# Second landing buffer for the query weights, another order in the first units, and a last mixing in halves, in a fused transformer step on one Trainium2 core

## The chip, the cores and the metric

One core of a Trainium2 chip (trn2) runs the whole program in one launch. The metric is the device time of one execution in microseconds; lower is better. Before the change it is 645.16 us, the median of three runs (643.43 to 646.09).

## The reference

Three blocks follow each other on `x` (2 sequences of 64 tokens, width 512): a cross-attention to a context of 1024 tokens of width 256, a Mamba-2 layer with a mixture of 8 experts, and a self-attention with a mixture of 32 experts. Each takes the layer norm of x and adds its result. The change touches the first block alone:

```python
def xattn(text, vision, mask, Wq, Wk, Wv, Wo):     # 16 heads of 128, 8 key/value heads
    q = (text @ Wq).reshape(B, T, 16, 128).transpose(0, 2, 1, 3)
    k = (vision @ Wk).reshape(B, 1024, 8, 128).transpose(0, 2, 1, 3)
    v = (vision @ Wv).reshape(B, 1024, 8, 128).transpose(0, 2, 1, 3)
    k, v = jnp.repeat(k, 2, axis=1), jnp.repeat(v, 2, axis=1)
    scores = jnp.einsum('bhtd,bhsd->bhts', q, k) / sqrt(128)
    attn = softmax(where(mask, scores, -inf))
    out = jnp.einsum('bhts,bhsd->bhtd', attn, v)
    return out.transpose(0, 2, 1, 3).reshape(B, T, 2048) @ Wo

x = x + xattn(layernorm(x), ctx_1024, mask, Wq, Wk, Wv, Wo)
x = x + mamba_and_experts(layernorm(x))
x = x + attention_and_experts(layernorm(x))
```

## The kernel before

The engines' programs are written out by hand, with semaphores between them; each engine and each DMA queue works strictly in its written order. A value in full precision goes to TensorE (PE) as two parts in a reduced format: ScalarE (ACT) copies the "high" part, VectorE (DVE) subtracts it from the value and gets the "low" part, and `mm3` (lines 469 to 471) makes one product of three matmuls.

**The cross-attention.** Instead of making keys and values, the kernel folds Wk into the query: for each of the eight key/value heads j (a pair of query heads) it makes q from the weights of j (`x_q`), transposes it (`x_qT`), and multiplies it with Wk of j (`x_qproj`), so that scores are taken against the context itself (`x_score`). After the softmax (`x_max` on DVE, `x_exp` on ACT, `x_recip` on DVE, `x_scale` on ACT) the probabilities are transposed (`x_probT` on PE, `x_pT_high` and `x_pT` as high and low) and mixed with the context (`x_mix`); then Wv and Wo of j follow (`x_value`, `x_out`). The work is cut into 8 units: unit u takes pair of heads u // 2 ("two j") for sequence u % 2, and has two parts g = 0, 1. Units 0 and 1 are written out singly; units 2 to 7 run through `x_unit(u)`, which each engine has in its own version. In `x_unit(u)` for u = 2 to 5, PE makes the scores of g = 0, half the mixing of unit u-1, the scores of g = 1, the other half of that mixing, and then `x_q(u + 2)`, the query of a later pair.

**The query weights.** Wq and Wk of one j are 1280 columns (640 KB). They land in the tile `qk_sb`, from which `qk_high(j)` on ACT makes `qkh` (line 1141) and `qk_low(j)` on DVE makes `qkl` (line 1543, the line of all low parts). `qkl` lies in the same memory as `qk_sb`: the low part is made in place. So the weights of the next j may be loaded only when the matmuls that read `qkl` are through, and SP's queue waits for that (`qp_ready`) ahead of each load:

```python
for u in range(2, UNITS_X):
    sp.wait_ge(LO["vo"], u - 1)
    load(vo_sb[:], vo[u - 1], L["vo"])
    if u + 2 < XKV:
        sp.wait_ge(qp_ready, u + 2)
        load(qk_sb[:], qk[u + 2], L["qk"])
```

j = 0 and 1 are used in full precision straight from `qk_sb` (`x_q_full`, `x_qproj_full`). `vo_sb` takes Wv and Wo of j in the same manner.

**Shared memory.** The ring of 8 slots (128 x 2048 each) carries the weights of all later stages. In the cross-attention its slots 4 to 7 hold probabilities and context parts, and slots 0 to 3 receive `in_w`, the first weights of the Mamba layer, which nobody reads before the last unit. The mask is loaded by ACT's own DMA queue; SP's queue issues all other loads. The accumulator of the block is `ACC`.

**The end.** After unit 7, PE runs `x_mix(7, 0)` and `x_mix(7, 1)`, of 24 matmuls each, both of which need all of the transposed probabilities; then the last two j's values and outputs. `wo_done` counts up when the block's output is complete.

Of the kernel before, what the change touches and what calls it, by code (L numbers as in the profile page):

```python
# [24 lines left out]
P = 128  # L25
B, S, D = 2, 64, 512
# [5 lines left out]
PAIR = 2  # L32
# [90 lines left out]
def build(nc, x, mask, ctx, ctxT, qk, vo, vecs, rows, rope, in_w, out_w, w1, w2, wkv, wq, wo, gu, dn, out):  # L123
    stack = ExitStack()
    with stack:
        def sem(name):
            return stack.enter_context(nc.semaphore(name))
# [119 lines left out]
        ACC = PS[:, 0, :]  # L247
        x_scores = [PS[:, 1:3, :].rearrange("p a n -> p (a n)"), PS[:, 3:5, :].rearrange("p a n -> p (a n)")]

        def x_qp(j):  # L250
            return PS[:, 2 if j == 2 else 4, :]

# [5 lines left out]
        def x_co(u, kc=None):  # L258

            if kc is None:  # L260
                return PS[:, 5, :]
            if u == UNITS_X - 1:
                return PS[:, 5 + kc, 0:256]
            return PS[:, 5, kc * 256:(kc + 1) * 256]

        x_ma, x_mb = PS[:, 7, 0:256], PS[:, 7, 256:512]


        L = {n: sem("ld_" + n) for n in ("x", "qk", "vo", "mask", "cT0", "cT0b", "cT1", "cx0", "cx1", "vec", "row", "rope", "bc", "out")}
# [57 lines left out]
        def _(sp):  # L327
            def load(dst, src, s):
                sp.dma_start(dst, src).then_inc(s, 16)

            def ring_load(c, src, lap=None, free=None):
# [4 lines left out]
                n = src.shape[-1]  # L336
                sp.dma_start(ring[:, slot, 0:n], src).then_inc(ring_loaded[slot], 16)

            load(xt[:], x, L["x"])
            load(qk_sb[:], qk[0], L["qk"])  # L340
            for n in range(2):
                load(cT[:, 0, :, n * 512:(n + 1) * 512], ctxT[:, 0, :, n * 512:(n + 1) * 512], L["cT0" if n == 0 else "cT0b"])
            load(cx[:, 0], ctx[:, 0], L["cx0"])

            sp.wait_ge(qp_ready, 1)
            load(qk_sb[:], qk[1], L["qk"])
            load(cT[:, 1], ctxT[:, 1], L["cT1"])
            sp.wait_ge(qp_ready, 2)
            load(qk_sb[:], qk[2], L["qk"])
            load(cx[:, 1], ctx[:, 1], L["cx1"])  # L350
            load(vo_sb[:], vo[0], L["vo"])
            load(row[:], rows.to_broadcast([P, ROWS]), L["row"])
# [6 lines left out]
                load(bc_w[rows_, TAPS:TAPS + 2], vecs[0:DS, V_CB + XC + c:V_CB + XC + c + 2], L["bc"])  # L359
            stream = [in_w[k] for k in range(KD)]  # L360
            stream += [w1[0], w1[1], w1[2], w2[0], w1[3], w2[1]]
            sp.wait_ge(qp_ready, 3)
            load(qk_sb[:], qk[3], L["qk"])
            for c in range(4):
                ring_load(c, stream[c])
            for u in range(2, UNITS_X):
                sp.wait_ge(LO["vo"], u - 1)
                load(vo_sb[:], vo[u - 1], L["vo"])
                if u + 2 < XKV:
                    sp.wait_ge(qp_ready, u + 2)  # L370
                    load(qk_sb[:], qk[u + 2], L["qk"])
            sp.wait_ge(LO["vo"], XKV - 1)
            load(vo_sb[:], vo[XKV - 1], L["vo"])

# [88 lines left out]
        def _(pe):  # L463
# [54 lines left out]

            def x_q_full(j):

                pe.wait_ge(L["qk"], 16 * j + 16)
                for h in range(2):
                    for k in range(KD):
                        if j == 0 and h == 0 and k % 2 == 0:
                            pe.wait_ge(nT_first, 1 + k // 2)
                        w = qk_sb[:, k * 256 + h * P:k * 256 + (h + 1) * P]
                        i = mm(x_ma[:, h * P:(h + 1) * P], w, nT[:, k, :], start=(k == 0), stop=(k == KD - 1))
                i.then_inc(q0_ready, 1)

            def x_qproj_full(j):  # L530

                pe.wait_ge(q0_copied, j + 1)
                for kc in range(KC):
                    w = slice(KD * 256 + kc * P, KD * 256 + (kc + 1) * P)
                    i = mm(x_qp(j)[:, kc * 256:(kc + 1) * 256].rearrange("p (b h q) -> p b h q", b=B, h=2), qk_sb[:, w],
                           q_sb[:].rearrange("p (h b q) -> p b h q", b=B, h=2), start=True, stop=True)
                i.then_inc(qp_ready, 1)

# [42 lines left out]
            def x_mix(u, kc):  # L581

                b = u % B
                if kc == 0:
                    if u < B:
                        pe.wait_ge(LO["cx"], 2 * b + 2)
                    pe.wait_ge(pT_copied, u * 4 + 4)
                w = slice(kc * P, (kc + 1) * P)
                for s in range(SC):
                    i = mm3(x_co(u, kc).rearrange("p (g q) -> p g q", g=PAIR), (cxh[:, b, s, w], cxl[:, b, s, w]),  # L590
                            (pTh[:, s], pTl[:, s]), start=(s == 0), stop=(s == SC - 1))
                if kc or u == UNITS_X - 1:
                    i.then_inc(co_ready, 1)

            def rows_of_head(a):
# [93 lines left out]
            x_probT(1, 1)  # L689
            for u in range(2, UNITS_X):  # L690
                x_unit(u)
            x_mix(UNITS_X - 1, 0)
            x_mix(UNITS_X - 1, 1)
            pe.wait_ge(LO["vo"], XKV)
            pe.wait_ge(coT_copied, UNITS_X)
            last = [(qkh, qkl), (voh, vol)]
# [398 lines left out]
        def _(act):  # L1095
# [40 lines left out]
                nc.scalar.copy(high[:, k, 0:DI], ring[:, C_IN + k, 0:DI]).then_inc(H["in"], 1)  # L1136

            def qk_high(j):
                act.wait_ge(L["qk"], j * 16 + 16)
                act.wait_ge(qp_ready, j)  # L1140
                nc.scalar.copy(qkh[:], qk_sb[:]).then_inc(H["qk"], 1)  # L1141

            def vo_high(j):
                act.wait_ge(L["vo"], j * 16 + 16)
# [71 lines left out]
            cT_high(0, 1)  # L1216
            x_qp_high(0)
            nT_high(1, 0, 4, nT)
            x_exp(0, 0)
            x_qp_high(1)  # L1220
            x_scale(0, 0)
            x_pT_high(0, 0)
            cT_high(1, 0)
            cT_high(1, 1)
            qk_high(2)
            x_softmax(0, 1)
            x_q_copy(2, x_ma)
            cx_high(0, 0)
            x_pT_high(0, 1)
            x_qT_high(2)  # L1230
            cx_high(0, 1)
            x_exp(1, 0)
            x_qp_high(2)
            x_scale(1, 0)
            x_exp(1, 1)
            qk_high(3)
            x_scale(1, 1)
            x_coT_high(0)
            x_q_copy(3)
            x_pT_high(1, 0)  # L1240
# [257 lines left out]
        def _(dve):  # L1498
# [98 lines left out]

            def qk_low(j):
                dve.wait_ge(H["qk"], j - 1)
                low(qkl[:], qk_sb[:], qkh[:]).then_inc(LO["qk"], 1)  # L1600

            def vo_low(j):
                dve.wait_ge(H["vo"], j + 1)
# [511 lines left out]
```

## Time and profile before

| | |
|---|---|
| median of 3 runs | 645.16 us (643.43 to 646.09) |
| profiled execution | 641.99 us, of which the span of the trace is 640.3 us |
| PE busy | 610.9 us (95%) |
| PE weight load busy | 497.6 us (78%) |
| DVE busy | 511.0 us (80%) |
| ACT busy | 434.7 us (68%) |
| DMA | 160.61 MB, 251 GB/s over the span |
| chain that ended last | PE 76%, DVE 11%, DMA 5%, ACT 4%, issue 3% |
| mean granted clock of TensorE | 0.992 of full |

The cross-attention takes the first 180.95 us of the span. Starts are in us from the span's start. A matmul's record is longer than the distance to the next one, since matmuls are pipelined; the distance is what it costs. A row's part in square brackets is the idle time of the engine ahead of it and what ended that.

### The profile page before, as it was taken

What the parts mean: (1) busy time and instruction counts of PE and PEld (TensorE: products, weight loads), DVE (VectorE), ACT (ScalarE), POOL (GpSimd) and SP (SyncE); (2) the same over time, 40 slices, a digit from 0 to 9 for tenths busy, and PEclk for the clock granted to TensorE, in tenths of its full rate; (3) what the DMA queues carried; (4) which work ended last, traced back from release to release, by engine and by line L of the source; (5) the groups of instructions that cost most, each with busy time, mean ns of one, the idle gap of its engine ahead of it and who ended that gap; (6) DMA issues with size and microseconds to landing.
All of it is one profiled execution on the core that took longest, in us unless ns stands there. A gap on an engine that the chain in (4) does not pass through costs nothing.

```text
span 640.3 us, 8979 instructions
## 1 busy us (share of the span) xinstructions
PE 610.9 (95%) x3142; PEld 497.6 (78%) x3142; DVE 511.0 (80%) x713; ACT 434.7 (68%) x556; POOL 11.6 (2%) x24
## 2 busy tenths in 40 slices
PE   8778988989899999999999999999999999999998
PEld 7667877878788578888888888767665788888886
DVE  5655544555679799999999998798876899999996
ACT  3755554565737598888888886556466778778774
POOL 1000000000040000000000000000000000000000
PEclk9999988999999999999999999999999999999999
DMA  7572112200194389999999999886744799999990
GB/s 308 189 302 85 35 49 82 83 30 28 69 378 175 128 332 362 348 354 353 355 357 348 362 353 350 299 287 238 244 151 165 270 356 370 354 376 368 343 370 30
DMA packets 26667, 160.61 MB, mean 251 GB/s; under 512 B 3344, under 2 KB 3472, under 8 KB 10768
## 3 DMA queue, kind: packets, MB, share of 16 engines
q1 hardware_dynamic: 26496, 159.99, 66.8%
q8 instruction: 17, 0.28, 0.2%
q10 hardware_dynamic: 144, 0.26, 0.1%
q14 instruction: 10, 0.08, 0.0%
HBM read 159.97 MB, written 0.26 MB: 250 GB/s over the span
## 4 chain that ended last, share of the span: by engine, by line
PE 76%; DVE 11%; DMA 5%; ACT 4%; issue 3%; SPq 0%; POOL 0%; DVEq 0%; POOLq 0%; ACTq 0%
PE PS L469 19%; PE PS L471 18%; PE PS L470 18%; DMA qk_sb<-in_qk 4%; PE PS L979 4%; DVE ring_low L1543 3%; PE PS L878 2%; PE PS L916 2%; DVE qkl L1543 2%; PE PS L578 1%; PE PS L492 1%; PE PS L1054 1%; PE PS L751 1%; DVE vol L1543 1%; ACT qkh L1141 1%
## 5 line engine op out<-in xcount | busy, mean ns | idle before, releaser
L1543 DVE TENSOR_TENSOR ring_low<-ring,high 128x2048 fp32r<-128x2048 f32 (+1 forms) x139 | 278.3, 2020 | 4.4 <-ACT high L1110 3.4
L1110 ACT CAST high<-ring 128x2048 fp32r<-128x2048 f32 (+1 forms) x137 | 230.7, 1712 | 13.3 <-PE PS L471 6.6
L469 PE MATMUL PS<-high,nTl 128*128 128x512 f32 x296 | 116.5, 394 | 0.5 <-DVE ring_low L1543 0.5
L471 PE MATMUL PS<-ring_low,nTh 128*128 128x512 f32 x296 | 115.5, 390 | 0.0
L470 PE MATMUL PS<-high,nTh 128*128 128x512 f32 x296 | 115.2, 389 | 0.0
L469 PE MATMUL PS<-high,hTl 128*128 128x512 f32 x182 | 76.5, 420 | 0.0
L471 PE MATMUL PS<-ring_low,hTh 128*128 128x512 f32 x182 | 71.6, 394 | 0.0
L470 PE MATMUL PS<-high,hTh 128*128 128x512 f32 x182 | 71.3, 392 | 0.0
L469 PEld LDWEIGHTS PS<-high,nTl 128*128 128x128 f32 x296 | 55.6, 188 | 12.5 <-DVE ring_low L1543 0.7
L471 PEld LDWEIGHTS PS<-ring_low,nTh 128*128 128x128 f32 x296 | 55.6, 188 | 11.7
L470 PEld LDWEIGHTS PS<-high,nTh 128*128 128x128 f32 x296 | 55.6, 188 | 11.3
L471 PEld LDWEIGHTS PS<-ring_low,hTh 128*128 128x128 f32 x182 | 34.2, 188 | 7.7
L470 PEld LDWEIGHTS PS<-high,hTh 128*128 128x128 f32 x182 | 34.4, 189 | 5.5
L1375 ACT ACTIVATE h_silu<-PS,rs 128x512 f32<-128x512 f32 x32 | 22.0, 689 | 24.5 <-PE PS L471 24.5
L469 PEld LDWEIGHTS PS<-high,hTl 128*128 128x128 f32 x182 | 34.2, 188 | 5.1
L469 PE MATMUL PS<-ring_low,cxl 128*128 128x256 f32 x128 | 36.5, 285 | 1.6 <-DVE ring_low L1543 1.4
L470 PE MATMUL PS<-ring_low 128*128 128x256 f32 x128 | 36.2, 283 | 0.0
L471 PE MATMUL PS<-ring_low 128*128 128x256 f32 x128 | 36.2, 283 | 0.0
L1543 DVE TENSOR_TENSOR hTl<-PS,hTh 128x256 fp32r<-128x256 f32 (+1 forms) x65 | 35.7, 550 | 0.3 <-ACT hTh L1358 0.2
L1565 DVE CUSTOM_DVE_ANT_0 pr<-PS,spare 128x1024 f32<-128x1024 f32 x16 | 19.5, 1220 | 20.3 <-issue 20.2
L1486 ACT ACTIVATE h_silu<-PS,rs 128x256 f32<-128x256 f32 x33 | 15.6, 473 | 29.6 <-PE PS L471 29.5
L1543 DVE TENSOR_TENSOR ring_low<-PS,ring_low 128x512 fp32r<-128x512 f32 x32 | 20.6, 685 | 13.5 <-ACT ring_low L1157 13.4
(317 smaller groups left out, 997.3 us busy)
## 6 DMA issues: line engine op xcount, KB each, us to landing
ring<-in_w SPq DMA_DIRECT2D x64, 1024.0 KB, 4.8
ring<-in_gu SPq DMA_DIRECT2D x33, 1024.0 KB, 6.9
ring<-in_dn SPq DMA_DIRECT2D x33, 512.0 KB, 6.5
ring<-in_wq SPq DMA_DIRECT2D x8, 1024.0 KB, 4.8
ring<-in_wo SPq DMA_DIRECT2D x8, 1024.0 KB, 4.8
qk_sb<-in_qk SPq DMA_DIRECT2D x8, 640.0 KB, 4.9
vo_sb<-in_vo SPq DMA_DIRECT2D x8, 640.0 KB, 3.9
ring<-in_in_w SPq DMA_DIRECT2D x4, 1024.0 KB, 9.7
```

The lines of the kernel that those rows point to most:

```text
L469: mm(dst, sl, mh, start=start, stop=False, **kw)
L470: mm(dst, sh, mh, start=False, stop=False, **kw)
L471: return mm(dst, sh, ml, start=False, stop=stop, **kw)
L492: mm(bank[:, 0:P], ident[:], ident[:], start=True, stop=True)
L878: i = nc.tensor.transpose(PS[:, 3 + par, c * P:(c + 1) * P], h_act[:, par, c * P:(c + 1) * P], ident[:])
L916: i = mm(PS[:, bank, :], nT[:, k, :], ring[:, c % SLOTS, k * 512:(k + 1) * 512], start=(k == 0), stop=(k == KD - 1))
L979: i = mm(ACC, aoT[:, u % 2, c, :], ring[:, c0 % SLOTS, c * D:(c + 1) * D], start=(u == 0 and c == 0), stop=(u == UNITS - 1 and c == 3), sk ...
L1110: nc.scalar.copy(high[:, c % HIGHS, 0:n], ring[:, c % SLOTS, 0:n]).then_inc(hi_ready, 1)
L1375: act_fn(h_silu[:, par, :], PS[:, 1 + par, :], ACT.Silu, scale=rs[:, 2:3]).then_inc(silu_ready, 1)
L1486: act_fn(h_silu[:, par, 0:FF2], PS[:, 1 + par, 0:FF2], ACT.Silu, scale=rs[:, 2:3]).then_inc(gsilu_ready, 1)
L1543: return V.tensor_tensor(dst, src, hi.bitcast(F32), ALU.subtract)
L1565: V.tensor_tensor_reduce(out=pr[:, g, :], in0=x_scores[g], in1=madd[:, u % B, :], scale=1.0, scalar=2 * MASKED, op0=ALU.add, op1=ALU.max, ...
```

## The change

Query weights land in two places: j = 0 and 2 in `qk_sb`, all others in the first 1280 columns of the ring's slot 3 (`qk_raw`, with a semaphore `qk1` of its own). Slot 3 is not in `qkl`'s memory, so a load into it waits only until `qk_low` of the weights before is through (`LO["qk"]`). The fourth load of `in_w` moves from ahead of the units to behind the last use of slot 3. At the start SP loads the weights of j = 1 and the part of `ctxT` for sequence 1 ahead of `cx`. On ACT and DVE the order of the first two units changes. The last mixing is split by context chunks: first chunks 0 to 3 of both output halves, which need only the first part of each transposition, then chunks 4 to 7; its output goes to PSUM banks 3 and 4 in place of 5 and 6.

```diff
+        def qk_raw(j):
+            return qk_sb[:] if j in (0, 2) else ring[:, 3, 0:QKW]
+        def qk_landed(j):
+            return (L["qk"], 16 + 8 * j) if j in (0, 2) else (L["qk1"], 16 * max(1, j - 1))
...
             if u == UNITS_X - 1:
-                return PS[:, 5 + kc, 0:256]
+                return PS[:, 3 + kc, 0:256]
...
-            load(qk_sb[:], qk[0], L["qk"])
+            qk_load(0)
             for n in range(2):
                 load(cT[:, 0, :, n * 512:(n + 1) * 512], ctxT[:, 0, :, n * 512:(n + 1) * 512], L["cT0" if n == 0 else "cT0b"])
+            qk_load(1)
+            load(cT[:, 1], ctxT[:, 1], L["cT1"])
+            sp.wait_ge(qp_ready, 1)
+            qk_load(2)
             load(cx[:, 0], ctx[:, 0], L["cx0"])
-
-            sp.wait_ge(qp_ready, 1)
-            load(qk_sb[:], qk[1], L["qk"])
-            load(cT[:, 1], ctxT[:, 1], L["cT1"])
             sp.wait_ge(qp_ready, 2)
-            load(qk_sb[:], qk[2], L["qk"])
+            qk_load(3)
...
-            sp.wait_ge(qp_ready, 3)
-            load(qk_sb[:], qk[3], L["qk"])
-            for c in range(4):
+            for c in range(3):
                 ring_load(c, stream[c])
             for u in range(2, UNITS_X):
+                if u + 2 <= XKV:
+                    sp.wait_ge(LO["qk"], u)
+                if u + 2 < XKV:
+                    qk_load(u + 2)
+                elif u + 2 == XKV:
+                    ring_load(3, stream[3])
                 sp.wait_ge(LO["vo"], u - 1)
                 load(vo_sb[:], vo[u - 1], L["vo"])
-                if u + 2 < XKV:
-                    sp.wait_ge(qp_ready, u + 2)
-                    load(qk_sb[:], qk[u + 2], L["qk"])
...
-            x_mix(UNITS_X - 1, 0)
-            x_mix(UNITS_X - 1, 1)
+            pe.wait_ge(s_max, UNITS_X * PAIR)
+            for half in range(2):
+                pe.wait_ge(pT_copied, UNITS_X * 4 - 1 + half)
+                for kc in range(KC):
+                    part = slice(kc * P, (kc + 1) * P)
+                    for c in range(half * 4, half * 4 + 4):
+                        i = mm3(x_co(UNITS_X - 1, kc).rearrange("p (g q) -> p g q", g=PAIR),
+                                (cxh[:, B - 1, c, part], cxl[:, B - 1, c, part]), (pTh[:, c], pTl[:, c]),
+                                start=(c == 0), stop=(c == SC - 1))
+                    if half:
+                        i.then_inc(co_ready, 1)
...
             x_qp_high(0)
             nT_high(1, 0, 4, nT)
-            x_exp(0, 0)
+            x_softmax(0, 0)
             x_qp_high(1)
-            x_scale(0, 0)
-            x_pT_high(0, 0)
             cT_high(1, 0)
             cT_high(1, 1)
+            x_pT_high(0, 0)
             qk_high(2)
-            x_softmax(0, 1)
+            x_exp(0, 1)
+            cx_high(0, 0)
+            x_scale(0, 1)
             x_q_copy(2, x_ma)
-            cx_high(0, 0)
             x_pT_high(0, 1)
             x_qT_high(2)
+            x_exp(1, 0)
             cx_high(0, 1)
-            x_exp(1, 0)
             x_qp_high(2)
+            qk_high(3)
             x_scale(1, 0)
-            x_exp(1, 1)
-            qk_high(3)
-            x_scale(1, 1)
+            x_softmax(1, 1)
...
             x_qp_(1)
-            x_pT(0, 0)
             cT_low(1, 0)
+            cT_low(1, 1)
             x_max(0, 1)
-            cT_low(1, 1)
             qk_low(2)
             x_recip(0, 1)
+            x_pT(0, 0)
```

The order of SP's DMA issues from the last start-up load to unit 4's, before (`qk_sb<-in_qk` is a query weight, `vo_sb<-in_vo` a value weight, `ring<-in_in_w` the Mamba layer's first weights; the semaphore behind "waits" is what the queue stands for):

```order
L329 DMA bc_w<-in_vecs 64x2
L329 DMA qk_sb<-in_qk 128x1280 [waits qp_ready]
L337 DMA ring<-in_in_w 128x2048 x4
L329 DMA vo_sb<-in_vo 128x1280 [waits lo_vo]
L329 DMA qk_sb<-in_qk 128x1280 [waits qp_ready]
L329 DMA vo_sb<-in_vo 128x1280 [waits lo_vo]
L329 DMA qk_sb<-in_qk 128x1280 [waits qp_ready]
```

and of the change:

```order
L337 DMA bc_w<-in_vecs 64x2
L345 DMA ring<-in_in_w 128x2048 x3
L337 DMA ring<-in_qk 128x1280 [waits lo_qk]
L337 DMA vo_sb<-in_vo 128x1280 [waits lo_vo]
L337 DMA ring<-in_qk 128x1280 [waits lo_qk]
L337 DMA vo_sb<-in_vo 128x1280 [waits lo_vo]
L337 DMA ring<-in_qk 128x1280 [waits lo_qk]
```

The query weight of a unit now stands ahead of the value weight of that unit, waits for a low part of the unit before, and one load of `in_w` has left this place.

ACT's instructions from the first softmax to the third (units 0 and 1), before (`pr,xsum<-pr,nbias` is the exp, `pr<-pr,xval` the scaling, `qph<-PS` the high part of a folded query, `high<-cT` and `ring_low<-cx` those of the context, `ring_low<-PS` that of the transposed probabilities):

```order
L1175 ACTIVATE pr,xsum<-pr,nbias 128x1024 [waits nb_ready]
L1197 CAST qph<-PS 128x512 [waits qp_ready]
L1181 ACTIVATE pr<-pr,xval 128x1024 [waits x_dve]
L1157 CAST ring_low<-PS 128x4x128 [waits pT_ready] x2
L1208 CAST high<-cT 128x2x512 [waits ld_cT1] x2
L1141 CAST qkh<-qk_sb 128x1280 [waits qp_ready,ld_qk]
L1175 ACTIVATE pr,xsum<-pr,nbias 128x1024 [waits nb_ready]
L1181 ACTIVATE pr<-pr,xval 128x1024 [waits x_dve]
L1189 COPY q_sb<-PS 128x256 [waits q_ready]
L1213 CAST ring_low<-cx 128x1024 [waits ld_cx0]
```

and of the change:

```order
L1196 ACTIVATE pr,xsum<-pr,nbias 128x1024 [waits nb_ready]
L1202 ACTIVATE pr<-pr,xval 128x1024 [waits x_dve]
L1218 CAST qph<-PS 128x512 [waits qp_ready]
L1229 CAST high<-cT 128x2x512 [waits ld_cT1] x2
L1178 CAST ring_low<-PS 128x4x128 [waits pT_ready] x2
L1162 CAST qkh<-qk_sb 128x1280 [waits qp_ready,ld_qk]
L1196 ACTIVATE pr,xsum<-pr,nbias 128x1024 [waits nb_ready]
L1234 CAST ring_low<-cx 128x1024 [waits ld_cx0]
L1202 ACTIVATE pr<-pr,xval 128x1024 [waits x_dve]
L1210 COPY q_sb<-PS 128x256 [waits q_ready]
```

The scaling now precedes the high part of the folded query, the context's high parts precede those of the probabilities, and a context part fills the place between exp and scaling.

## Rows read from the trace of the kernel before

**Rows 1.** Windows by stage: start-up and units 0-1, units 2 to 5, units 6-7, the rest.
```profile
core 0: us, PE busy (x) PEld busy (x) DVE busy (x) ACT busy (x) POOL busy (x), PEclk, DMA share, GB/s
0.00:53.10 53.10, 44.10 (x256) 37.53 (x256) 32.22 (x59) 30.64 (x43) 2.64 (x18) 0.97 0.63 241
53.10:73.81 20.71, 17.62 (x117) 15.85 (x117) 10.84 (x24) 11.44 (x17) 0.00 (x0) 1.00 0.17 64
73.81:95.69 21.88, 19.32 (x122) 17.68 (x121) 10.85 (x22) 11.44 (x17) 0.00 (x0) 0.92 0.17 61
95.69:117.91 22.22, 19.47 (x122) 17.77 (x121) 10.85 (x23) 11.43 (x17) 0.00 (x0) 0.92 0.17 60
117.91:138.13 20.22, 17.89 (x122) 16.21 (x121) 10.75 (x22) 11.33 (x17) 0.00 (x0) 1.00 0.17 66
138.13:180.95 42.82, 39.69 (x272) 36.00 (x271) 25.03 (x50) 24.75 (x37) 4.74 (x3) 1.00 0.23 78
180.95:640.30 459.35, 452.82 (x2142) 356.56 (x2141) 410.45 (x517) 333.65 (x408) 4.27 (x4) 1.00 0.81 303
```

**Rows 2.** PE's waits from 53.1 to 138.1 us, in total: all of them.
```profile
PE PS L469 <- DVE qkl L1543: 10.6, 4, 3.0
```

**Rows 3.** Timeline of PE: the first matmul of `x_q(4)` to `x_q(7)`.
```profile
64.96 0.36 PE L469 MATMUL PS<-qkh,nTl 128*128 128x256 f32 x1 [2.97 <-DVE qkl L1543]
...
86.25 0.35 PE L469 MATMUL PS<-qkh,nTl 128*128 128x256 f32 x1 [2.56 <-DVE qkl L1543]
...
107.61 0.36 PE L469 MATMUL PS<-qkh,nTl 128*128 128x256 f32 x1 [2.75 <-DVE qkl L1543]
...
130.08 0.35 PE L469 MATMUL PS<-qkh,nTl 128*128 128x256 f32 x1 [2.29 <-DVE qkl L1543]
```

**Rows 4.** The chain that ended last, in unit 2 (start, us, what).
```profile
56.91 5.10 DMA qk_sb<-in_qk
62.03 1.27 ACT qkh L1141
63.32 1.50 DVE qkl L1543
```

**Rows 5.** Timeline of DVE in unit 2: maximum of part g = 1, and its bias.
```profile
59.16 1.22 DVE L1565 CUSTOM_DVE_ANT_0 pr<-PS,spare 128x1024 f32<-128x1024 f32 x1 [2.33 <-issue]
...
60.42 0.15 DVE L1568 TENSOR_SCALAR nbias<-xmax 128x1 f32<-128x1 f32 x1
```

**Rows 6.** Window with the second stretch of lower clock.
```profile
87.00:92.00 5.00, 5.00 (x26) 4.53 (x25) 1.41 (x3) 2.16 (x4) 0.00 (x0) 0.66 0.00 0
```

**Rows 7.** Timeline of PE, waits in units 0 and 1.
```profile
19.94 1.09 PE L578 MATMUL PS<-ident,pr 128*128 128x128 f32 x8 [1.72 <-ACT pr L1181]
...
27.84 0.39 PE L469 MATMUL PS<-qkh,nTl 128*128 128x256 f32 x1 [0.67 <-DVE qkl L1543]
...
41.76 0.38 PE L469 MATMUL PS<-qkh,nTl 128*128 128x256 f32 x1 [0.88 <-DVE qkl L1543]
...
44.55 1.06 PE L578 MATMUL PS<-ident,pr 128*128 128x128 f32 x8 [1.10 <-DVE coTl L1543]
...
47.27 1.94 PE L578 MATMUL PS<-ident,pr 128*128 128x128 f32 x8 [1.43 <-DVE ring_low L1543]
```

**Rows 8.** Timeline of ACT: the scaling of unit 0, part 0.
```profile
18.74 1.15 ACT L1181 ACTIVATE pr<-pr,xval 128x1024 f32<-128x1024 f32 x1
```

**Rows 9.** The mask's one transfer, its reader on DVE, and the first maximum.
```profile
DMA to landing us min/median/max: 7.8/7.8/7.8
...
12.26 1.22 DVE L1669 TENSOR_SCALAR spare<-spare 128x2048 f32<-128x2048 uint8 x1
...
14.57 1.23 DVE L1565 CUSTOM_DVE_ANT_0 pr<-PS,spare 128x1024 f32<-128x1024 f32 x1
```

**Rows 10.** ACT's DMA queue from 9 to 10 us: packets, MB, share of 16 engines.
```profile
q10 hardware_dynamic: 40, 0.08, 21.0%
```

**Rows 11.** Timeline of PE: the first matmul of the last mixing.
```profile
170.13 0.38 PE L469 MATMUL PS<-ring_low,cxl 128*128 128x256 f32 x1 [1.45 <-DVE ring_low L1543]
```

More of the change, by code:

```diff
@@ L262, in x_co @@
             if u == UNITS_X - 1:
-                return PS[:, 5 + kc, 0:256]
+                return PS[:, 3 + kc, 0:256]
             return PS[:, 5, kc * 256:(kc + 1) * 256]
         x_ma, x_mb = PS[:, 7, 0:256], PS[:, 7, 256:512]
-        L = {n: sem("ld_" + n) for n in ("x", "qk", "vo", "mask", "cT0", "cT0b", "cT1", "cx0", "cx1", "vec", "row", "rope", "bc", "out")}
+        L = {n: sem("ld_" + n) for n in ("x", "qk", "vo", "mask", "qk1", "cT0", "cT0b", "cT1", "cx0", "cx1", "vec", "row", "rope", "bc", "out")}
         ring_loaded = [sem(f"ring_loaded{i}") for i in range(SLOTS)]
@@ L337, in ring_load, with qk_load @@
                 sp.dma_start(ring[:, slot, 0:n], src).then_inc(ring_loaded[slot], 16)
+            def qk_load(j):
+                load(qk_raw(j), qk[j], qk_landed(j)[0])
             load(xt[:], x, L["x"])
-            load(qk_sb[:], qk[0], L["qk"])
+            qk_load(0)
             for n in range(2):
                 load(cT[:, 0, :, n * 512:(n + 1) * 512], ctxT[:, 0, :, n * 512:(n + 1) * 512], L["cT0" if n == 0 else "cT0b"])
+            qk_load(1)
+            load(cT[:, 1], ctxT[:, 1], L["cT1"])
+            sp.wait_ge(qp_ready, 1)
+            qk_load(2)
             load(cx[:, 0], ctx[:, 0], L["cx0"])
-            sp.wait_ge(qp_ready, 1)
-            load(qk_sb[:], qk[1], L["qk"])
-            load(cT[:, 1], ctxT[:, 1], L["cT1"])
             sp.wait_ge(qp_ready, 2)
-            load(qk_sb[:], qk[2], L["qk"])
+            qk_load(3)
             load(cx[:, 1], ctx[:, 1], L["cx1"])
@@ L519, in x_q_full @@
             def x_q_full(j):
-                pe.wait_ge(L["qk"], 16 * j + 16)
+                pe.wait_ge(*qk_landed(j))
                 for h in range(2):
@@ L525, in x_q_full @@
                             pe.wait_ge(nT_first, 1 + k // 2)
-                        w = qk_sb[:, k * 256 + h * P:k * 256 + (h + 1) * P]
+                        w = qk_raw(j)[:, k * 256 + h * P:k * 256 + (h + 1) * P]
                         i = mm(x_ma[:, h * P:(h + 1) * P], w, nT[:, k, :], start=(k == 0), stop=(k == KD - 1))
@@ L534, in x_qproj_full @@
                     w = slice(KD * 256 + kc * P, KD * 256 + (kc + 1) * P)
-                    i = mm(x_qp(j)[:, kc * 256:(kc + 1) * 256].rearrange("p (b h q) -> p b h q", b=B, h=2), qk_sb[:, w],
+                    i = mm(x_qp(j)[:, kc * 256:(kc + 1) * 256].rearrange("p (b h q) -> p b h q", b=B, h=2), qk_raw(j)[:, w],
                            q_sb[:].rearrange("p (h b q) -> p b h q", b=B, h=2), start=True, stop=True)
@@ L591, in x_mix @@
                             (pTh[:, s], pTl[:, s]), start=(s == 0), stop=(s == SC - 1))
-                if kc or u == UNITS_X - 1:
+                if kc:
                     i.then_inc(co_ready, 1)
@@ L1138, in qk_high @@
             def qk_high(j):
-                act.wait_ge(L["qk"], j * 16 + 16)
+                act.wait_ge(*qk_landed(j))
                 act.wait_ge(qp_ready, j)
-                nc.scalar.copy(qkh[:], qk_sb[:]).then_inc(H["qk"], 1)
+                nc.scalar.copy(qkh[:], qk_raw(j)).then_inc(H["qk"], 1)
             def vo_high(j):
@@ L1599, in qk_low @@
                 dve.wait_ge(H["qk"], j - 1)
-                low(qkl[:], qk_sb[:], qkh[:]).then_inc(LO["qk"], 1)
+                low(qkl[:], qk_raw(j), qkh[:]).then_inc(LO["qk"], 1)
             def vo_low(j):
```

## The prediction

> **What bounds the kernel now.** I read the windows by stage first, then PE's waits, then the chain that ended last, then the timelines around each wait. PE is busy 95% of the span, so a gain must be time in which PE stands, or works at a lower clock. From 180.95 us on, nothing is changed: the last window [rows 1] holds 459.35 us in which PE is busy for 452.82 at clock 1.00. The first 180.95 us are the place. Units 2 to 5 take 20.71, 21.88, 22.22 and 20.22 us [rows 1]. In all four together PE has a single kind of wait: four times, 10.6 us in total, for the low part of the query weights [rows 2]. The timeline shows them at the first matmul of `x_q`: 2.97, 2.56, 2.75 and 2.29 us [rows 3]. The chain tells what stands behind: the load of the weights takes 5.10 us from issue to landing, then ACT makes the high part in 1.27 and DVE the low part in 1.50 [rows 4]. The load starts at 56.91, far into the unit that needs it, since the landing place is also that of `qkl`. Both middle units also have a mean granted clock of 0.92, and the start-up window 0.97 [rows 1].
>
> How long is such a unit if PE neither waits nor slows down? Length, less the wait, less (1 - clock) times the length: 20.71 - 2.97 = 17.74; 21.88 - 2.56 - 1.75 = 17.57; 22.22 - 2.75 - 1.78 = 17.69; 20.22 - 2.29 = 17.93. Four stretches agree within 0.4 us, so this is PE's own work, and ACT and DVE, each busy for some 11 of it [rows 1], have room.
>
> **Part 1, the landing place in the ring.** A load into slot 3 waits for the low part of the weights before. That of j = 3 is made around 41 us (its reader starts at 41.76 [rows 7]), so the weights of j = 4 are issued there and not at 56.91, and land some 5 us later, ahead of ACT's need by over 10 us. In later units the issue comes right behind `x_q(u + 1)`'s low part, about 14 us ahead of its use in a unit of 17.7, against 5.10 for the load: 9 us are left if a transfer is late. The value weight's load keeps its condition and is not held up: the `lo_qk` wait that now stands ahead of it is met in the unit before.
>
> What is late next? In unit 2 the maximum of part 1 starts at 59.16 when the scores are there; its bias starts at 60.42 [rows 5], so the low part of the weights could start at about 60.5 and end, 1.5 later, at 62.0. PE meanwhile runs half the mixing. Its last matmul before the wait ended at 64.96 - 2.97 = 61.99. So in even units PE still waits some 0.1 to 0.4 us, in odd units (0.7 us of `x_value` more on PE) nothing. New waits: 2 x 0.25 = 0.5. **Gain of the waits: 10.6 - 0.5 = 10.1 us.** Ends: 8.6, if 0.5 is lost in each unit, to 11 (the pipeline's drain at each wait goes too).
>
> One load of `in_w` moves behind the last use of slot 3, to around unit 6. Its reader is at the end of the block, tens of us later; the DMA share there is 0.17 to 0.23 [rows 1]. Nothing.
>
> **Part 2, the clock.** Three stretches run at the lower level: the window 87 to 92 us has a mean clock of 0.66 [rows 6], full speed (2.4 GHz) and half (1.2 GHz) mixed, which costs 0.34 x 5.0 = 1.7 us. Two lie in units 3 and 4: 1.75 + 1.78 = 3.5 us; one is in the start window: 0.03 x 53.1 = 1.6 us [rows 1]. Each follows PE's waits: 2.56 us at 86.25 and 2.75 us at 107.61 [rows 3], and 0.88, 1.10 and 1.43 in a row at 41.76 to 47.27 [rows 7]. But 2.97 at 64.96 and 2.29 at 130.08 had no fall after them (clock 1.00 in units 2 and 5). With the waits gone I expect the falls to go: **5.1 us**, ends 0 and 5.1. The Trainium skill says the same in the page "TensorE: Matmul & The Clock Gate", Part 1: the clock is gated down when PE has been idle and released by sustained activity. By that rule alone the 5.1 us come back whole.
>
> **Part 3, the order of units 0 and 1.** PE's waits there are 1.72, 0.67, 0.88, 1.10 and 1.43 us [rows 7]. (a) The first scaling ran at 18.74 [rows 8], behind the high part of the folded query; now it runs ahead of it, and the weights of j = 1 have landed before PE asks. The scaling, and with it the transposition that PE waits 1.72 for, can start up to 1.0 us sooner; the next scores wait for the folded query, up to 0.5 later than without the move, but its weights too are there 0.5 sooner. I take 0.9 at the next maximum, between 0.4 and 1.4. (b) `cT_low(1, 1)` ahead of the maximum: 0.67 goes to some 0.4, gain 0.3. (c) `qk_high(3)` and the exp of unit 1 come earlier, the weights are there: 0.88 goes. (d) The context's mixing output is then split sooner, since ACT is no longer late with unit 1's last scaling: 1.10 goes to 0.2. The last, 1.43, is a pair of high and low parts between two transpositions that the change leaves. **Sum 0.9 + 0.3 + 0.9 + 0.9 = 3.0 us**, ends 1.5 and 4.
>
> What speaks against this part is the mask. It goes through ACT's queue and lands 7.8 us after its issue; DVE reads it at 12.26 without a wait, for 1.22 us, and the first maximum, which needs it, starts at 14.57 when the scores are there [rows 9]. SP's queue now carries 0.64 MB more beside it. From 9 to 10 us ACT's queue moved 0.08 MB in a share of 21.0% [rows 10], so the two queues are served in turn, and the engines together move 0.08 / 0.21 = 0.38 MB a us. Served in turn, the mask is hardly later: cost 0. Behind all of the 0.64 MB it is 1.7 us later, 13.96 at the latest, its reader ends at 15.2 and the maximum loses 0.6. I take 0.2. The Trainium skill has a rule that speaks against the change here ("DMA: Bandwidth & Descriptors", section "Queues, rings and completion order"): a transfer's semaphore moves only behind every earlier write of that DMA engine, over all its queues. By it the late end holds and the sum loses 0.6 in place of 0.2.
>
> **Part 4, the last mixing.** PE waits 1.45 us for the low parts [rows 11]. The first half now needs one low part less, 0.6 us on DVE; against it both outputs end close together, so that their high and low parts no longer lie beside matmuls. **0.5 us**, ends -0.5 and 1.0. The matmuls are the same 48.
>
> **Sum.** 10.1 + 5.1 + 3.0 - 0.2 + 0.5 = 18.5 us. Against the profiled execution, 641.99, that is 623.5. The median of the runs shown, 645.16, stands 3.2 above it; from there it is 626.7. Between the two I forecast **625.0 us**.
>
> **The rivals.**
> - *Forecast, 0.60*: 619 to 628.
> - *The clock does not come back, 0.22.* For it: falls after waits of only 1.1 and 1.43 us near 47 [rows 7], one of which stays, and two waits without a fall. Gain 13.5 to 16: 628 to 632 with the median's offset.
> - *Another wait takes the place, 0.12.* ACT and DVE gain no time for the chain maximum, exp, reciprocal, scaling, transposition, high and low part; if a unit of 17.7 us gets 1.5 us of it, 6 us are lost: 631. Against it: in rows 2 no such wait appears, though with PE's stop of 2.5 us the chain had that much more time; this is what I can't exclude.
> - *The loads come no earlier, 0.02.* SP's queue is in order; if the value weight's wait held up the next query weight, parts 1 and 2 would give nothing and 3.4 us would remain: 641.
> - *Something behind the block gives it back, 0.02.* The later weights are requested by semaphores of this block and move with it, so I see no fixed time; otherwise 645.
> - *Slower, 0.02*: the clock. Where PE now works on end, the lower level could come in each part of each unit. At 1.7 us a stretch [rows 6], 16 of them cost 27 us in place of 5.1, and with 13.5 gained the time is 641.99 - 13.5 + 22.1 = 650.6. It decides from 11 stretches on. Against it: the 459 us with PE busy on end have clock 1.00 [rows 1].
>
> **How the numbers follow.** 0.5% is 3.2 us, about what a measurement of this kernel can tell from no change. All cases but the last three lie more than that below 645.16; of those the first (641) is just faster. Faster 0.95, same 0.03, slower 0.02. The range: at the low end the profile's own 623.5 less some 4 for the upper ends of parts 1, 3 and 4, about 619; at the high end 626.7 plus the 5.1 of the clock, 632, which also holds the case of the other wait.
>
> **What would show it.** In the changed profile PE's wait for `qkl` in units 2 to 5 should be under 0.5 us each, their lengths 17.6 to 18.0, and `qkh` on ACT should have no DMA wait ahead of it. The clock of each window should be 1.00. The maximum of unit 2 should start near 48.5 instead of 53.10, and the block should end near 162 instead of 180.95. Wrong would be: units above 18.5 us with a wait for `pr`, `ring_low` or `coTl` in place of `qkl`; a clock below 0.97 in any window; or a window behind the block longer than 460 us.

## The result and the profile after

The change takes 624.55 us, the median of four runs (624.26 to 624.74), against 644.64 us before (four runs, 643.43 to 646.09): a ratio of 0.9687, 95% interval 0.9665 to 0.9709. The forecast was 625.0 us, 619 to 632. The profiled execution of the change took 624.74 us with a span of 623.0.

The windows of the change by the same stages as in [rows 1] (start-up and units 0 and 1, units 2 to 5 one by one, units 6 and 7 to the end of the block, the rest); the bounds are again the starts of the units' first maximum on DVE:

```profile
core 0: us, PE busy (x) PEld busy (x) DVE busy (x) ACT busy (x) POOL busy (x), PEclk, DMA share, GB/s
0.00:49.41 49.41, 42.99 (x256) 37.34 (x256) 32.01 (x58) 30.66 (x44) 2.65 (x18) 1.00 0.69 252
49.41:67.35 17.94, 17.62 (x116) 15.87 (x117) 10.86 (x24) 11.13 (x17) 0.00 (x0) 1.00 0.22 74
67.35:85.31 17.96, 17.86 (x122) 16.18 (x121) 10.76 (x23) 11.34 (x17) 0.00 (x0) 1.00 0.25 74
85.31:103.45 18.14, 17.96 (x122) 16.25 (x121) 10.85 (x22) 11.44 (x17) 0.00 (x0) 1.00 0.24 73
103.45:121.41 17.96, 17.86 (x122) 16.18 (x121) 10.76 (x22) 11.34 (x17) 0.00 (x0) 1.00 0.26 96
121.41:163.50 42.09, 39.44 (x270) 35.82 (x269) 25.02 (x50) 24.74 (x37) 4.52 (x3) 1.00 0.22 76
163.50:623.00 459.50, 453.03 (x2143) 356.76 (x2142) 410.63 (x517) 333.69 (x408) 4.49 (x4) 1.00 0.81 303
```

Each of units 2 to 5 now takes 17.9 to 18.1 us, where they took 20.2 to 22.2. The clock column is 1.00 in every window. From the first instruction on DVE behind the block (163.75 us, before the change 180.99) to the end of the span it is 459.25 us, where it was 459.31: nothing is given back.

PE's waits from the start to 165 us in the change (engine and line, what it waited for: total, times, longest):

```profile
PE PS L590 <- ACT pr L1202: 2.4, 3, 1.1
PE PS L504 <- POOL ident L435: 1.6, 1, 1.6
PE PS L590 <- DVE ring_low L1563: 1.4, 1, 1.4
PE PS L481 <- DVE cxl L1563: 1.3, 2, 0.7
PE PS L481 <- DVE ring_low L1563: 0.9, 1, 0.9
PE PS L481 <- DVE coTl L1563: 0.5, 1, 0.5
PE PS L547 <- DVE q_sb L1692: 0.5, 1, 0.5
PE PS L481 <- DVE qkl L1563: 0.2, 1, 0.2
```

The row for `qkl` was 10.6 us in units 2 to 5 alone [rows 2]; what is left in it, 0.2 us, belongs to `x_q(2)` in unit 0. The timelines of unit 2 show how it now goes. On ACT the high part of the query weights has no wait for its load ahead of it:

```profile
53.18 1.15 ACT L1202 ACTIVATE pr<-pr,xval 128x1024 f32<-128x1024 f32 x1 [1.08 <-DVE xval L1595]
54.24 1.25 ACT L1162 CAST qkh<-ring 128x1280 fp32r<-128x1280 f32 x1
```

On DVE their low part follows right behind the bias of the second maximum:

```profile
56.74 0.15 DVE L1588 TENSOR_SCALAR nbias<-xmax 128x1 f32<-128x1 f32 x1
56.81 1.48 DVE L1563 TENSOR_TENSOR qkl<-ring,qkh 128x1280 fp32r<-128x1280 f32 x1
```

On PE this is the end of the half mixing and the start of `x_q(4)`:

```profile
58.02 0.28 PE L483 MATMUL PS<-ring_low 128*128 128x256 f32 x1
...
58.44 0.36 PE L481 MATMUL PS<-qkh,nTl 128*128 128x256 f32 x1
58.63 0.28 PE L482 MATMUL PS<-qkh,nTh 128*128 128x256 f32 x1
```

Matmuls of this width follow each other at 0.12 us; from 58.02 to 58.44 it is 0.42. So the new wait of an even unit is 0.30 us. It has no row among the waits, since the record of the matmul ahead of it lasts 0.28 us and covers most of it. In unit 2 of the kernel before, `x_q(4)` starts at 64.96 [rows 3], and the matmul ahead of it is

```profile
61.71 0.28 PE L471 MATMUL PS<-ring_low 128*128 128x256 f32 x1
```

Counted in the same way, from start to start, that wait was 3.25 - 0.12 = 3.13 us.

### The profile page after: what moved, and what is told of

Read it like the earlier page. It is cut to its first block, busy times and chain, and to the rows that moved or that the text cites. A ratio compares the mean times of both kernels' runs of the same rounds, so it can differ in the third digit from the quotient of the medians.

```text
span 623.0 us, 8980 instructions
## 1 busy us (share of the span) xinstructions
PE 606.8 (97%) x3142; PEld 494.4 (79%) x3142; DVE 510.9 (82%) x713; ACT 434.3 (70%) x556; POOL 11.7 (2%) x24
## 4 chain that ended last, share of the span: by engine, by line
PE 85%; DVE 8%; ACT 4%; issue 2%; DMA 1%; POOL 0%; DVEq 0%; POOLq 0%; ACTq 0%
PE PS L481 22%; PE PS L483 21%; PE PS L482 21%; PE PS L1000 4%; PE PS L899 2%; DVE ring_low L1563 2%; PE PS L937 2%; PE PS L504 2%; PE PS L590 1%; PE PS L1075 1%; PE PS L772 1%; PE PS L973 1%; DMA vo_sb<-in_vo 1%; ACT pr L1196 1%; DVE cxl L1563 1%
## 5 line engine op out<-in xcount | busy, mean ns | idle before, releaser
L483 PEld LDWEIGHTS PS<-ring_low,nTh 128*128 128x128 f32 x296 | 55.6, 188 | 11.7
L1585 DVE CUSTOM_DVE_ANT_0 pr<-PS,spare 128x1024 f32<-128x1024 f32 x16 | 19.5, 1221 | 20.8 <-issue 20.7
L1196 ACT ACTIVATE pr<-pr,nbias 128x1024 f32<-128x1024 f32 x16 | 18.5, 1154 | 17.1 <-DVE nbias L1588 17.1
```

The lines of the kernel that those rows point to most:

```text
L483: return mm(dst, sh, ml, start=False, stop=stop, **kw)
L1585: V.tensor_tensor_reduce(out=pr[:, g, :], in0=x_scores[g], in1=madd[:, u % B, :], scale=1.0, scalar=2 * MASKED, op0=ALU.add, op1=ALU.max, ...
```

## The experiments

All times are medians of device time. Each set of experiments has executions of the kernel before on the same chip beside it: 644.68 us beside e1 to e4, 644.38 beside e5, e7, e8 and f1, 644.84 beside e9 and f6. The change itself stands at 623.83 us in the second set (e8) and at 624.84 in the third (e9). The first set has none, and e1 to e4 are compared with the 624.55 us of the result. Single stages are compared in the traces, between two marks, as the medians of the change alone differ by 1.0 us.

| run | what it is | us | ratio to before |
|---|---|---|---|
| e1_old_order | the change with the old order in units 0 and 1 | 628.10 | 0.9749 (0.9728 to 0.9770) |
| e2_whole_mix | the change with the last mixing whole | 625.41 | 0.9709 (0.9688 to 0.9729) |
| e3_late_issue | the change, loads into slot 3 issued late | 639.08 | 0.9923 (0.9902 to 0.9944) |
| e4_warm_before | before, matmuls in the waits | 641.93 | 0.9956 (0.9939 to 0.9973) |
| e5_start_loads | the change with the old start-up loads | 624.24 | 0.9687 (0.9662 to 0.9712) |
| e7_ring_alone | early loads into slot 3 from j = 3, nothing else | 629.92 | 0.9764 (0.9737 to 0.9791) |
| e8_after_again | the change | 623.83 | 0.9687 (0.9661 to 0.9713) |
| f1_banks | the change and two other PSUM banks in unit 1 | 622.88 | 0.9664 (0.9639 to 0.9689) |
| e9_after_third | the change | 624.84 | 0.9680 (0.9658 to 0.9701) |
| f6_banks_late_copy | f1 and a later cast | 622.35 | 0.9641 (0.9620 to 0.9661) |

**e3_late_issue: the place or the time of the load?**

```diff
+                sp.wait_ge(LO["vo"], u - 1)
+                load(vo_sb[:], vo[u - 1], L["vo"])
                 if u + 2 <= XKV:
-                    sp.wait_ge(LO["qk"], u)
+                    sp.wait_ge(qp_ready, u + 2)
                 if u + 2 < XKV:
                     qk_load(u + 2)
-                sp.wait_ge(LO["vo"], u - 1)
-                load(vo_sb[:], vo[u - 1], L["vo"])
```

> The change, but each load of query weights 4 to 7 into slot 3 is issued where it was issued before, behind the value weights and qp_ready. Theory A (the early issue is the gain, not the place): PE's wait for qkl is back, 2.3 to 3.0 us in each of units 2 to 5, and with it one to three stretches of lower clock; units 20.2 to 22.2 us, time 636 to 642. Rival (the place itself matters, since qkl is no longer made in place): units stay near 18 us, time near 625.

Measured: 639.08 us, 14.5 over the change and 5.6 under the kernel before. The order in the first units and the halves of the last mixing are still those of the change here. In units 2 to 5 PE waits for `qkl` again, as the row of its waits from 49 to 134 us says:

```profile
PE PS L481 <- DVE qkl L1563: 10.9, 4, 3.0
```

And two of the four windows of units 2 to 5 have a lower clock:

```profile
49.08:71.22 22.14, 19.04 (x116) 17.34 (x117) 10.84 (x24) 11.11 (x17) 0.00 (x0) 0.92 0.16 60
71.22:91.70 20.48, 17.91 (x122) 16.22 (x121) 10.76 (x23) 11.35 (x17) 0.00 (x0) 1.00 0.18 65
91.70:112.71 21.01, 17.97 (x122) 16.26 (x121) 10.84 (x22) 11.44 (x17) 0.00 (x0) 1.00 0.18 63
112.71:134.38 21.67, 19.30 (x122) 17.67 (x121) 10.85 (x22) 11.44 (x17) 0.00 (x0) 0.92 0.16 61
```

Those are the figures of the kernel before [rows 1], but this time units 2 and 5 are the slow ones, not 3 and 4. The place alone gives nothing in these units; it is what lets the load be issued early.

Since each unit has its fall of the clock in one of the two traces and not in the other, they give the price of a fall. The last column takes out what the waits for `qkl` themselves differ by, from start to start of the matmuls on both sides of each:

| unit | with the fall | without | difference | less the waits' difference |
|---|---|---|---|---|
| 2 | 22.14 (e3) | 20.71 (before) | 1.43 | 1.44 |
| 3 | 21.88 (before) | 20.48 (e3) | 1.40 | 1.38 |
| 4 | 22.22 (before) | 21.01 (e3) | 1.21 | 1.45 |
| 5 | 21.67 (e3) | 20.22 (before) | 1.45 | 1.38 |

A fall costs 1.4 us of a unit, not the 1.75 that the clock column alone would say.

**e4_warm_before: do the waits bring the clock down?**

```diff
                     pe.wait_ge(s_max, u * PAIR + 1)
+                    keep_warm(10, PS[:, 2, :])
                     x_q(PAIR * p + 2 + b, x_scores[0][:, 0:256])
```

> The kernel before, with ten idle-time matmuls of the identity (about 2.2 us) put ahead of x_q in units 2 to 5, where PE waits for qkl; the output is the same. Theory A (the waits bring the clock down): waits for qkl shrink from 10.6 to about 2 us, but the units take no longer and no shorter than 20.7 and 20.2 us in units 2 and 5; units 3 and 4 come down from 21.9 and 22.2 to 20.3 to 20.8, granted clock 1.00 in units 2 to 5, time 640 to 642 against 644.6. Rival (the clock falls have another cause): mean clock 0.92 stays in two units and the time is that of before or up to 1 us longer.

`keep_warm`, a helper of the kernel, multiplies the identity with itself and leaves its result unread. PE now has 2.4 us of such matmuls in each wait; what is left of the four waits for `qkl` is 2.7 us in total. Windows of units 2 to 5:

```profile
54.17:75.13 20.96, 19.87 (x136) 18.10 (x137) 10.85 (x23) 11.12 (x17) 0.00 (x0) 1.00 0.17 64
75.13:95.52 20.39, 20.15 (x142) 18.46 (x141) 10.75 (x22) 11.34 (x17) 0.00 (x0) 1.00 0.18 65
95.52:116.33 20.81, 20.22 (x142) 18.51 (x141) 10.85 (x23) 11.43 (x17) 0.00 (x0) 1.00 0.18 64
116.33:137.61 21.28, 20.14 (x142) 18.46 (x141) 10.75 (x22) 11.33 (x17) 0.00 (x0) 1.00 0.16 62
```

No stretch of lower clock is left in these units. Over eight executions the mean clock is 0.997 to 1.000, where eleven of the kernel before have 0.987 to 0.992, and the time is 2.75 us shorter. So it is PE's standing still that brings the clock down in units 2 to 5. Six of the eight executions have 0.997, one stretch somewhere; the waits of the start, which had one too, have no such matmuls here. The gain is smaller than the two falls: in this trace the four units take 83.4 us, where they took 85.0, and two falls at 1.4 are 2.8. The difference is in the loads, which took 5.35, 5.03, 5.27 and 5.93 us to land, 21.6 together, where the chain before has 5.10 in unit 2 [rows 4] and 20.1 in all four. Why they landed later was not tested. The expected 20.3 to 20.8 us held for units 3 and 4 (20.39 and 20.81); units 3 and 4 are 1.5 and 1.4 us shorter than before, which is the price of a fall found in e3. Unit 2 came out 0.26 us too long and unit 5 1.1, and their loads took 0.25 and 1.1 us longer than before.

**e1_old_order: the order in units 0 and 1.** The ScalarE and VectorE lists of the kernel before, all else as in the change.

```diff
-            x_softmax(0, 0)
+            x_exp(0, 0)
             x_qp_high(1)
+            x_scale(0, 0)
+            x_pT_high(0, 0)
             cT_high(1, 0)
             cT_high(1, 1)
-            x_pT_high(0, 0)
...
```

> The change with the order on ScalarE and VectorE in units 0 and 1 as before. Theory A (the order gives about 3 us, as predicted): the maximum of unit 2 starts 2.5 to 4 us later than in the change (49.4 becomes 52 to 53), units 2 to 5 keep 18.0 us each, time 627 to 629. Theory B (the start-up gain comes from the loads and the clock): the maximum of unit 2 starts under 1 us later, time 625 to 626.

628.10 us. From the first maximum (15.48) to that of unit 2 (52.49) it takes 37.01 us; in the change (15.38 to 49.41) 34.03. The order is worth 2.98 us. Its units 2 to 5 take 17.9 to 18.2 us each. Three of its four executions have a mean clock of 0.997, as with one stretch of lower clock; of the fourteen of the change four have it. The median is 3.6 us over that of the change for this reason too. The early loads at the start are kept here: the second maximum comes 8.86 us after the first, where it took 9.27 in the kernel before (14.57 to 23.84). So with the old order the early weights of j = 1 are worth 0.41 us there.

**e2_whole_mix: the halves.**

```diff
-            for half in range(2):
-                pe.wait_ge(pT_copied, UNITS_X * 4 - 1 + half)
...
+            x_mix(UNITS_X - 1, 0)
+            x_mix(UNITS_X - 1, 1)
```

> The change with the last mixing whole, first one output half and then the other. Theory A (halves give 0.5 us): the stretch from unit 6's first maximum to the end of the block is 42.6 to 43.0 us instead of 42.3, time 625.0 to 625.5. Rival: 0 or slightly faster, since with the whole mixing the first output's high and low parts lie beside the second half's matmuls: 624.0 to 624.6.

From unit 6's first maximum to the end of the block 42.86 us (120.32 to 163.18), in the change 42.34 (121.41 to 163.75), and 42.86 in the kernel before (138.13 to 180.99). The halves give 0.52 us. In e5, e8 and e9, whose last mixing is that of the change, the same stretch is 42.31, 42.17 and 42.48 us. The medians, 625.41 and 624.55, differ in the same direction, but at 0.1% that is within their spread (624.24 to 625.79).

**e5_start_loads: the loads at the start.** Weights 0 to 2 in `qk_sb` one after the other, `cx` first again.

```diff
+            load(cx[:, 0], ctx[:, 0], L["cx0"])
+            sp.wait_ge(qp_ready, 1)
             qk_load(1)
             load(cT[:, 1], ctxT[:, 1], L["cT1"])
-            sp.wait_ge(qp_ready, 1)
-            qk_load(2)
-            load(cx[:, 0], ctx[:, 0], L["cx0"])
             sp.wait_ge(qp_ready, 2)
+            qk_load(2)
             qk_load(3)
```

> The change, but the start-up loads in the order of before: query weights 0, 1 and 2 one after the other in qk_sb, cx ahead of those of j = 1 and of the second ctxT; from j = 3 on, slot 3 as in the change. Theory A (the early load of j = 1 is hidden by the first maximum and its copy on VectorE): the second maximum starts within 0.3 us of the change's, counted from the first, time 624.3 to 625.2. Rival (the load is on the path): 0.5 us or more at the second maximum and at the end, time 625.2 to 626.

624.24 us beside 623.83 for the change; the two spreads overlap. First to second maximum: 14.48 to 23.12, 8.64 us, exactly that of the change (15.38 to 24.02). The early load of j = 1 is hidden: with the new order ACT reaches the high part of the folded query only behind the first scaling, at 18.71 us in e5, and the product was there at 18.30 (17.17 and 1.13). To the maximum of unit 2 it is 34.20 against 34.03 and 34.07.

**e7_ring_alone: one part without the others.** The change less what e1, e2 and e5 take away.

```diff
+            return qk_sb[:] if j < 3 else ring[:, 3, 0:QKW]
...
+                if u + 2 <= XKV:
+                    sp.wait_ge(LO["qk"], u)
+                if u + 2 < XKV:
+                    qk_load(u + 2)
...
```

> One part of the change alone: query weights from j = 3 on land in slot 3 and are issued early; start-up loads, the order in units 0 and 1 and the whole last mixing are as before. Theory A (parts add up: 644.6 less some 13 for the waits and the clock in units 2 to 5, the start stretch nearly as before): the maximum of unit 2 starts at 52 to 53.5, units 2 to 5 take 18.0 us each, one fall of the clock near 48 us in most runs (mean clock 0.997), time 628.5 to 630. Rival (the parts need each other): units 2 to 5 longer than 18.3 us, time above 631.

629.92 us, 14.5 under the kernel before: that much of the 20 us is this part's. The parts add up within about 1 us: 629.92 less 3.0 (order), 0.5 (halves), 0.4 (start-up loads with the old order, see e1) and 1.3 (one stretch of lower clock, below) is 624.7, and the change beside it has 623.83. Units 2 to 5 take 17.88, 17.95, 18.16 and 17.96 us. The maximum of unit 2 starts at 53.98, a little later than expected; the stretch of lower clock lies between 20 and 25 us in this trace, not near 48.

**f1_banks and f6_banks_late_copy: what PE still waits for.** Behind the 1.6 us of the very start, the largest single wait left in the block is 1.44 us ahead of unit 1's second transposition. It stands for DVE's copies out of the banks which both parts share. In unit 1 banks 3 and 4 are free by then.

```diff
-            banks = (1, 2) if u >= UNITS_X - 2 and g == 0 else (6, 5)
+            banks = (1, 2) if u >= UNITS_X - 2 and g == 0 else (3, 4) if (u, g) == (1, 1) else (6, 5)
...
-                        pe.wait_ge(pT_copied, u * 4 + 2)
+                        pe.wait_ge(*((s_max, u * PAIR + 2) if u == 1 else (pT_copied, u * 4 + 2)))
...
                 if b == 0:
+                    if u == 2:
+                        pe.wait_ge(pT_copied, u * 4)
                     x_qproj(PAIR * p + 1)
```

> The change, and the transposed probabilities of unit 1, part 1 go to PSUM banks 3 and 4 in place of 5 and 6, so that TensorE need not wait there for VectorE's copies of part 0 (1.44 us). Theory A: that wait goes, the context's low parts on VectorE become the next limit, 0.8 to 1.4 us are gained, time 623.2 to 623.9. Rival: VectorE's chain of low parts sets the start of unit 2 anyway, 0 gained, 624.6.

First maximum to that of unit 2: 32.61 us (14.35 to 46.96) against 34.07 (14.23 to 48.30) in e8's trace of the change. The trace gains the whole wait, 1.46 us; the medians, 622.88 against 623.83, differ by 0.95, and the time is 0.3 us under the expected range.

```diff
-                if u == UNITS_X - 1:
-                    in_high(0)
                 x_pT_high(u, 0)
...
                 x_unit(u)
+            in_high(0)
             vo_high(XKV - 1)
```

> f1_banks, and ScalarE makes the high part of the first Mamba weight (1.05 us) behind unit 7's transposed probabilities instead of ahead of them. Theory A (that cast is on the path of the last mixing, and free where ScalarE waits for the last value weights): TensorE's wait of 0.9 us ahead of the last mixing goes, the stretch from unit 6's first maximum to the end of the block is 41.2 to 41.6 us instead of 42.3, and time is 0.7 to 1.0 us under f1_banks, 621.9 to 622.3. Rival: the wait moves to the scaling or to the last value weights, 0 to 0.3 us gained.

622.35 us (621.79 to 622.53) beside 624.84 for the change (e9). From unit 6's first maximum to the end of the block it is 41.42 us (120.12 to 161.54) where e9's trace has 42.48, and the wait for `ring_low` is gone from PE's rows, which begin:

```profile
PE PS L590 <- ACT pr L1204: 2.5, 3, 1.1
PE PS L504 <- POOL ident L435: 1.6, 1, 1.6
PE PS L481 <- DVE cxl L1564: 1.5, 2, 0.8
```

This version is faster than both kernels, 2.5 us under the change and 22.5 under the kernel before.

**e8_after_again and e9_after_third: the spread.**

> The change once more, as the yardstick of this call. If the differences between executions of the kernel before come from the number of stretches at the lower clock (3 to 5, mean clock 0.992 to 0.987), the change, with none, spreads by less than 1 us, around 624.5, at mean clock 0.999 to 1.000.

> The change once more, as the yardstick of this call: 623.8 to 624.6, mean clock 0.997 to 1.000.

The change spread from 623.48 to 625.17 us over these ten executions, and e8 alone by 1.6 us where under 1 was expected. Five of them have a mean clock of 1.000 and 623.8 us on average, four have 0.997 and 625.0 us, and one has 0.999 (624.84 us). So a stretch of lower clock is still in some executions of the change. The kernel before was executed 29 times beside the experiments. Grouped by the mean clock of the execution:

| mean granted clock | executions | mean us |
|---|---|---|
| 0.992 | 6 | 643.5 |
| 0.989 | 17 | 644.7 |
| 0.987 | 5 | 646.0 |
| 0.984 | 1 | 647.8 |

A stretch like that of [rows 6] takes 0.0027 off the mean clock (1.7 of 640 us). By that, an estimate, these are executions with 3, 4, 5 and 6 stretches, and those of the change at 0.997 have one. The means lie 1.2, 1.3 and (from one execution) 1.8 us apart, in the change 1.2.

## Why the prediction was right, and where its steps missed

**The waits in units 2 to 5** (10.1 us forecast): right in mechanism and in size. The four units of the kernel before take 85.03 us, less two falls of the clock at 1.4 (e3) 82.2, those of the change 72.0: 10.2 us. The wait for `qkl` fell from 3.13 to 0.30 us in unit 2, and the row of waits shows none in units 3 and 5. The new wait in even units, 0.30, is within the 0.1 to 0.4 of the forecast. What I had not seen are two gaps of 0.2 us, from start to start of the matmuls, ahead of the transpositions in odd units (at 78.73 and 81.45), where I had put nothing. e3, without the early issue, loses 14.5 us, waits and clock together, and e7, with nothing but it, gains 14.5: it carries most of the whole.

**The clock** (5.1 us forecast): right in mechanism, too large in size. The falls are gone from the profiled execution, and e4 shows that in units 2 to 5 it is the waits which bring them: with matmuls in them, no stretch was left there. The Trainium skill's rule cited ahead of the result ("TensorE: Matmul & The Clock Gate", Part 1: idleness gates the clock, activity releases it) agrees with this trace, with its 0.66 in 87 to 92 us before and none after. The step that was off is the price: I took the lost clock, 1.7 us a stretch, for the lost time. In units 3 and 4 a stretch costs 1.4 us (e3). In the start it costs some 0.8, by this estimate: from the second maximum to that of unit 2 it takes 29.26 us before and 28.15 in e1, whose trace has no fall, and 0.28 of the difference is a shorter wait for `qkl` ahead of `x_q(3)` (0.88 us before, 0.60 in e1). Here the clock fell while PE still stood (46.5 to 47.0 us: PE busy 0.00, clock 0.72), so that part of the fall cost nothing. Why it is 1.4 and not 1.75 in units 3 and 4 was not tested. So the clock gave 2.8 + 0.8 = 3.6 us, not 5.1. Nor did it come back whole in every execution: four of the fourteen of the change have 0.997.

**The order of units 0 and 1** (3.0 us): from the first maximum to that of unit 2 the change gains 38.53 - 34.03 = 4.50 us, 0.8 of it the clock. The 3.7 that are left are 2.98 for the order (e1) and 0.69 that e1 has too: the early weights of j = 1 (0.41 at the second maximum) and the shorter wait ahead of `x_q(3)` (0.28). Of the four steps inside, (a) was mis-sized: at the second maximum the change is 0.63 us ahead (8.64 us from the first, 9.27 before), not 0.9. By e5 the new order has all of the 0.63 without the early weights as well, so the two do not add, as I had it. Step (b) in return is larger: PE's wait at `x_q(2)` fell from 0.67 [rows 7] to 0.20 us. In (c) and (d) the waits of 0.88 and 1.10 us are gone. A new wait stands against them, which the forecast does not have: 0.65 us for the low part of the context, which the new order makes PE reach sooner:

```profile
34.19 0.39 PE L481 MATMUL PS<-ring_low,cxl 128*128 128x256 f32 x1 [0.65 <-DVE cxl L1563]
```

**The mask** (0.2 us against the change): nothing. It landed 7.9 us after its issue, where it was 7.8 [rows 9], and DVE read it without a wait:

```profile
13.07 1.22 DVE L1689 TENSOR_SCALAR spare<-spare 128x2048 f32<-128x2048 uint8 x1
...
DMA to landing us min/median/max: 7.9/7.9/7.9
```

The second of `ctxT` and the weights of j = 1, issued ahead of it, took up to 10.4 and 11.7 us. So the mask did not wait for transfers that were issued earlier and were still under way. The Trainium skill's rule ("DMA: Bandwidth & Descriptors", section "Queues, rings and completion order") speaks of writes that came earlier in a DMA engine, and I had read it as transfers issued earlier. By the same section each engine takes the queues in turn, and with that the trace agrees.

**The last mixing** (0.5 us): 0.52 by e2.

**The sum.** 10.2 + 3.6 + 3.7 + 0.5 = 18.0, where the forecast has 18.5: the clock gave 1.5 less, the first units and the mask 0.9 more. 17.2 is what the traces differ by at the end of the block (180.99 and 163.75 us; the forecast said near 162). The missing 0.8 lie ahead of the first maximum, at 14.57 before and 15.38 after. They are none of the change's: two other traces of the change have it at 14.23 and 14.67, e1 has it at 15.48. The matmuls ahead of `x_q_full(0)` show what it is, here of the change:

```profile
6.02 1.06 PE L498 MATMUL PS<-ident,nrm 128*128 128x128 f32 x4
6.88 1.16 PE L504 MATMUL PS<-ident 128*128 128x128 f32 x6
```

and in the kernel before:

```profile
5.90 0.65 PE L486 MATMUL PS<-ident,nrm 128*128 128x128 f32 x4
...
6.39 0.83 PE L492 MATMUL PS<-ident 128*128 128x128 f32 x6
```

PE came up to its full rate earlier in that execution.

That 625.0 came so close to 624.55 has luck in it. I put the forecast between the profiled execution's sum and the median's, 623.5 and 626.7, for want of a reason. The profiled executions differ by 17.25 us, the medians by 20.1. One more stretch of the clock in the median execution (four, where the profiled one has three) is 1.3 of these 2.8 us, the start-up above 0.8, and the rest isn't explained by any run. From the profiled execution alone the sum gave too much, from the median too little, and the middle happened to fit.

**The rivals.** No other wait took the place in units 2 to 5 (18.0 us each, not 19.2). The loads did come earlier (e3 shows what it is when they don't), nothing behind the block gave time back (459.25 us), and the lower clock did not come with the denser work.

## What to carry to other kernels

Where a low part is made in place, the landing buffer is blocked until its last reader; a second landing place pays only if the queue issues the load early, so ask first which semaphore stands ahead of the issue. A wait of TensorE costs more than its length when it brings the clock down, here by 1.4 us, less than the clock that the window shows as lost: count stretches by the mean granted clock of many executions, since one profile may have fewer than the median, and price them by two traces that have them in different places. Differences under 1 us are read best between two marks inside one stage of the trace, not from the end of the program, where the start-up's scatter of about 1 us lies in between.

## What the runs showed of the hardware that was not expected

- The lower level of the clock (1.2 of 2.4 GHz) did not follow each wait of 2.3 to 3.0 us: in the profile before units 3 and 4 had it, in e3, with the same waits, units 2 and 5.
- Executions of one kernel differ by whole stretches: mean clocks of 0.992, 0.989, 0.987 and 0.984 and, with them, 643.5 to 647.8 us.
- A stretch that takes 1.7 us off the clock took 1.4 us of time in units 2 to 5 and 1.2 to 1.3 us between the means of executions that differ by one.
- TensorE reaches its full rate at the start of the program at times that differ by about 1 us between executions, though the granted clock is given as 1.00 there: the same ten matmuls of the first two groups took 0.65 and 0.83 us in the kernel before, 1.06 and 1.16 us in the change.
- A mask of 0.26 MB in ACT's queue landed 7.9 us after its issue with 0.64 MB more in SP's queue, where it was 7.8: the two queues are served side by side.
